# Attention scores with two heads side by side in the two row halves of TensorE, and two-bank maxima and exponentials

### Which function is being tuned?

```python
# layer 0: masked self-attention, cross-attention to 77 tokens, MLP
s = einsum('bqhd,bkhd->bhqk', q, k) * scale          # q, k with rope; 16 heads of 8
a = softmax(where(mask, s, min), axis=-1)
x = x + gate * (einsum('bhqk,bkhd->bqhd', a, v) @ attn_out_W)
x = x + gate * (cross_attention(ln(x), ctx) @ co_W)  # mask over the 77 keys
x = x + gate * mlp(ln(x))
# layer 1: one-head attention, router, three experts, gate
# layer 2: cross-attention to the 77 tokens
x = x + cross_attention(ada_ln(x), ada_ln(ctx)) @ Wp
# layer 3: self-attention without a mask, cross-attention, MLP
```

### Which lines change?

Each head gets its own 64-row half of the array: row 0 (or 64) holds a mask row, 48 rows the products and 3 rows the maxima's parts. Two heads are computed by two matmuls, one for each half, into two neighbouring banks. Such a pair of banks is one step for VectorE's maximum (one reduction over both, save in the masked attention, which keeps one for each bank) and for ScalarE's exponential. In the masked attention the exponential's product is cut further, into 64 rows by 64 columns, and so is the addition of the mask, for which a second copy of it with its halves swapped is made by DMA. The maxima's parts of a group of four heads are turned by one product of 72 columns in place of four of 12. Maxima and exponentials may each hold two pairs of banks (before: three banks each, out of the same seven), and three groups of exponentials may wait for `pv` (before: two). The key tile is half as large, its constant rows are loaded by DMA and no longer written by ScalarE, and the query and key stacks and rows come in one DMA for each half. The order of steps is computed anew with other constants.

```diff
-STACK = 2 * HD * COMBOS
-MASKROW = STACK
-MROW = STACK + 1
-ROWS = MROW + 6
+HALF = P // 2
+SROW = 1
+STACK = HD * COMBOS
+MROW = SROW + STACK
+ROWS = MROW + 3
...
-NSLOT = 2
+NSLOT = 3
+MAXW, MAXROWS, MAXCOLS = 16, 48, 72
...
-BANKS, MAX_BANKS, EXP_BANKS, PV_BANKS = 7, 3, 3, 1
+BANKS, MAX_PAIRS, EXP_PAIRS, PV_BANKS = 7, 2, 2, 1
...
-        ks = shared("ks", [P, 2, G, T], BF16)
+        ks = shared("ks", [P, G, T], BF16)
...
+            def pair(step):
+                return bank_all[:, BANK[step]:BANK[step] + 2, :]
...
-                def exp(k, s, a, hg, t):
+                def exp(k, s, a, hg, p):
...
-                    act.activation(pr[0:K, 4 * (group % NSLOT) + t % 4, :], bank(k)[0:K, :], ACT.Exp, scale=SCALE).then_inc(act_done, 1)
+                    at = 4 * (group % NSLOT) + 2 * (p % 2)
+                    act.activation(pr[0:K, at:at + 2, :], pair(k)[0:K, :, :], ACT.Exp, scale=SCALE).then_inc(act_done, 1)
...
-                def max(k, s, a, hg, t):
+                def max(k, s, a, hg, p):
...
+                    if a == 0:
+                        for e in range(2):
+                            ins = dve.tensor_tensor_reduce(b[:, e, :], b[:, e, :], mask_q[:, qb, :], 1.0, -3e38, ALU.add, ALU.max, dst[:, e, g, qb:qb + 1])
+                        ins.then_inc(dve_done, 1)
+                    elif a in SELF:
+                        dve.tensor_reduce(dst[:, :, g, qb], b[:, :, :], AX.X, ALU.max).then_inc(dve_done, 1)
                     else:
-                        dve.tensor_reduce(dst[:, t, :, :].rearrange("p g e -> p (g e)"),
-                                          b[:, 0:4 * NK].rearrange("p (h n) -> p h n", h=4), AX.X, ALU.max).then_inc(dve_done, 1)
+                        dve.tensor_reduce(dst[:, :, :, 2 * p:2 * p + 2],
+                                          b[:, :, 0:4 * NK].rearrange("p e (g t n) -> p e g t n", g=2, t=2), AX.X, ALU.max).then_inc(dve_done, 1)
...
-                    dve.tensor_copy(mrow[s][32 * (hg % 2):32 * (hg % 2) + 12, :], bank(k)[:, :].bitcast(BF16)[32 * (hg % 2):32 * (hg % 2) + 12, 0:T]).then_inc(dve_done, 1)
+                    dve.tensor_copy(mrow[s][:, hg % 2, :], bank(k)[:, :].bitcast(BF16)[0:MAXROWS, 0:P]).then_inc(dve_done, 1)
...
-                        g, e, qb = 2 * hg + t // 8, t // 4 % 2, t % 4
-                        ins = pe.matmul(b[:, :], qs[s][0:R, g, qb * P:(qb + 1) * P], ks[s][0:R, e, g, :], start=True, stop=True)
+                        g, qb = 2 * hg + p // TB, p % TB
+                        for e in range(2):
+                            r = HALF * e
+                            ins = pe.matmul(b[:, e, :], qs[s][r:r + MROW, g, qb * P:(qb + 1) * P], ks[s][r:r + MROW, g, :], start=True, stop=True)
                     else:
-                        for g in range(2):
-                            ins = pe.matmul(b[:, g * 2 * NK:(g + 1) * 2 * NK], qs[s][0:R, 2 * hg + g, t * P:(t + 1) * P],
-                                            ksc[s][0:R, 2 * hg + g, :, :].rearrange("p e n -> p (e n)"), start=True, stop=True)
+                        for n in range(4):
+                            g, t = 2 * hg + n // 2, 2 * p + n % 2
+                            for e in range(2):
+                                r = HALF * e
+                                ins = pe.matmul(b[:, e, n * NK:(n + 1) * NK], qs[s][r:r + MROW, g, t * P:(t + 1) * P], ksc[s][r:r + MROW, g, :], start=True, stop=True)
...
-                    for t in range(TB):
-                        ins = pe.transpose(b[32 * (hg % 2):32 * (hg % 2) + 12, t * P:(t + 1) * P], mp[s][:, hg % 2, t].rearrange("p g c e -> p (g c e)"), identb[:, :])
-                    ins.then_inc(pe_done, 1)
+                    pe.transpose(b[0:MAXCOLS, 0:P], mp[s][:, hg % 2, :], identb[:, :]).then_inc(pe_done, 1)
...
-                    if a in SELF:
-                        ins = pe.matmul(b[:, :], ks[s][0:ROWS, e, g, kb * P:(kb + 1) * P], qs[s][0:ROWS, g, :], start=True, stop=(a != 0))
-                        if a == 0:
-                            ins = pe.matmul(b[:, :], identb[:, :], mask_k[:, kb, :], start=False, stop=True)
+                    if a == 0:
+                        for e in range(2):
+                            r = HALF * e
+                            for c in range(2):
+                                pe.matmul(b[HALF * c:HALF * (c + 1), e, :], ks[s][r:r + ROWS, g, kb * P + HALF * c:kb * P + HALF * (c + 1)], qs[s][r:r + ROWS, g, :], start=True, stop=False)
+                        for e in range(2):
+                            r = HALF * e
+                            for c in range(2):
+                                m = mask_k if c == e else mask_s
+                                ins = pe.matmul(b[HALF * c:HALF * (c + 1), e, :], identb[r:r + HALF, r:r + HALF], m[r:r + HALF, kb, :], start=False, stop=True)
                     else:
-                        ins = pe.matmul(b[0:NK, :], ksc[s][0:ROWS, g, e, :], qs[s][0:ROWS, g, :], start=True, stop=True)
+                        for e in range(2):
+                            r = HALF * e
+                            if a in SELF:
+                                ins = pe.matmul(b[:, e, :], ks[s][r:r + ROWS, g, kb * P:(kb + 1) * P], qs[s][r:r + ROWS, g, :], start=True, stop=True)
+                            else:
+                                ins = pe.matmul(b[0:NK, e, :], ksc[s][r:r + ROWS, g, :], qs[s][r:r + ROWS, g, :], start=True, stop=True)
```

More of the change, by code:

```diff
@@ L101, with pairs @@
 }
-def tiles(a):
-    return 16 if a in SELF else 4
+def pairs(a):
+    return 8 if a in SELF else 2
 def of(s, *steps):
@@ L225 @@
 TABLE = {"exp": 1, "l1_exp": 1, "router_exp": 1, "gate": 1, "expert_h": 2, "gate_h": 2, "mlp_h": 3}
-BANKS, MAX_BANKS, EXP_BANKS, PV_BANKS = 7, 3, 3, 1
+BANKS, MAX_PAIRS, EXP_PAIRS, PV_BANKS = 7, 2, 2, 1
+NEVER = 1e9
+ROW_MODES = {"pv": 1, "max": 2, "exp": 2, "weigh": 4}
+SWITCH = .1
 WARM, WARM_FIRST = .22, 24
-TABLE_LOAD, TABLE_KEPT = 1.3, -155.5521
+TABLE_LOAD, TABLE_KEPT = 1.3, -1.50017
 RUN_OF = {("mlp_h", 0): True, ("mlp_h", FC - 1): False, ("gate_h", None): True, ("expert_h", 2 * E - 1): False}
-EAGER = {"chain": 0.402302, "rows": 0.079655, "max": 0.045613, "exp": 0.067963, "pv": -0.094917, "tables": 0.167988}
-URGE = ((1.48002, 0.56757, -0.01121, -0.28919, 0.53438, 0.18988, -0.51151, -1.49688),
[3 rows of a table removed]
+EAGER = {"chain": 0.40078, "rows": 0.07052, "max": 0.04413, "exp": 0.23641, "pv": -0.10578, "tables": 0.00799}
+URGE = ((1.5141, 0.48529, 0.1658, -0.07911, 0.40372, 0.3728, -0.92824, -2.23214),
[3 rows of a table added]
+OWN = {"rows": (0.06869, 0.14797, 0.30799, -0.14277, -0.04924),
+       "max": (0.10579, 0.06542, 0.35359, 0.08551, -0.07128),
+       "exp": (-0.03202, 0.347, -0.0559, 0.15083, -0.04946),
+       "pv": (-0.27949, 0.07082, -0.29505, -0.41475, -0.14311)}
+SAME = 0.00457
 CLOSING, CORE_PHASE = ("attn_out", "mlp_add", "l1_add"), {0: 0, 1: 1, 2: 4, 3: 5, 4: 6}
-FAIR, CAP = 0.0018983, 75.05742
+FAIR, CAP = 0.0018750, 54.13403
 class Order:
@@ L251, in __init__, with mode_of, turn @@
         self.pv_banks, self.pv_bank, self.pv_after = [None] * PV_BANKS, {}, {}
-        self.fill = {}
+        self.fill, self.mode = {}, 0
+    def mode_of(self, item):
+        return 3 if item[1:3] == ("exp", 0) else ROW_MODES.get(item[1], 0)
+    def turn(self, item):
+        return SWITCH if STEPS[item[1]][0] == "pe" and self.mode_of(item) != self.mode else 0.
     def holds(self, item):
@@ L266, in before @@
         if kind == "max":
-            a, hg, t = rest
+            a, hg, p = rest
             first = [me("sp", "stack", a, 0, hg // 2)] + ([me("sp", "stack", a, 1, hg)] if a in SELF else [me("sp", "ctx_stack", CL[a])] + ([me("pool", "bias", 2)] if a == 2 else []))
             second = []
-            if len(self.maxima) >= MAX_BANKS:
-                first.append(("dve", self.maxima[-MAX_BANKS]))
-            if t == 0 and len(self.rows[lane]) >= 2:
+            if len(self.maxima) >= MAX_PAIRS:
+                first.append(("dve", self.maxima[-MAX_PAIRS]))
+            if p == 0 and len(self.rows[lane]) >= 2:
                 second.append(("pool", self.rows[lane][-2]))
@@ L275, in before @@
         if kind == "exp":
[L276 to L280, removed]
+            a, hg, p = rest
+            first, second = [me("sp", "max_rows", a, hg), ("dve", (1, "e2_out", 2)), ("sp", (1, "mask_swap"))], []
+            if len(self.exps) >= EXP_PAIRS:
+                first.append(("act", self.exps[-EXP_PAIRS]))
+            if hg % 2 == 0 and p == 0:
                 free = [self.known([dep] if dep else []) for dep in self.pv_banks]
@@ L286, in before @@
                 second.append(me("act", "v", a))
-            if t % 4 == 0 and len(self.groups) >= NSLOT:
+            if p % 2 == 0 and len(self.groups) >= NSLOT:
                 second.append(("pe", self.groups[-NSLOT]))
@@ L291, in before @@
             a, hg, kb = rest
```

(94 more changed lines are left out.)

144 lines of the change are left out of this document (69 added, 75 removed), and 6 rows, old and new, of the table URGE.

### What does the profiler show before the change?

The page is one execution under the profiler, slowest core; times in us unless marked ns, Lnnn a source line. Parts: engine busy times, 40 slices in busy tenths (PEclk is TensorE's granted clock), DMA queues, the critical chain, the costliest instruction groups (busy, mean ns, idle before and its releaser), DMA issues.

```text
span 968.4 us, 15733 instructions
## 1 busy us (share of the span) xinstructions
PE 927.7 (96%) x5130; PEld 417.1 (43%) x5130; DVE 704.5 (73%) x1933; ACT 550.0 (57%) x1033; POOL 146.9 (15%) x388
## 2 busy tenths in 40 slices
PE   8979999999999999999999998999999999999998
PEld 8833533434334344444444544334333434324443
DVE  5688888879888757644454666899699998885742
ACT  5014554654656657684437362377576776686573
POOL 1022002002010012210111120022001112022210
PEclk7878999999999999999999998999999999999999
DMA  8040322013120113000020234012422141004301
GB/s 314 33 114 25 79 68 74 21 43 103 37 83 18 50 33 105 3 8 1 1 67 6 67 91 112 7 47 89 104 73 63 38 116 25 2 19 121 80 3 33
DMA packets 66324, 57.50 MB, mean 59 GB/s; under 512 B 19407, under 2 KB 63427, under 8 KB 65988
## 3 DMA queue, kind: packets, MB, share of 16 engines
q1 hardware_dynamic: 64996, 54.73, 19.9%
q10 hardware_dynamic: 1248, 1.77, 0.5%
HBM read 31.01 MB, written 24.49 MB: 57 GB/s over the span
## 4 chain that ended last, share of the span: by engine, by line
PE 83%; DVE 9%; issue 3%; ACT 2%; DMA 1%; POOL 0%; SPq 0%; ACTq 0%; DVEq 0%; POOLq 0%
PE pv_bank L1552 16%; PE bank L1530 11%; PE bank L1507 11%; PE bank L1532 6%; PE bank L1534 4%; PE bank L1663 3%; PE bank L1658 3%; PE bank L1611 3%; PE bank L1510 3%; PE bank L1612 3%; PE bank L1645 2%; PE bank L1577 2%; PE bank L1518 2%; DVE mx L1286 2%; PE bank L1480 2%
## 5 line engine op out<-in xcount | busy, mean ns | idle before, releaser
L1031 ACT ACTIVATE pr<-bank 128x512 f32<-128x512 f32 (+1 forms) x704 | 371.1, 601 | 150.0 <-PE bank L1532 98.4
L1283 DVE CUSTOM_DVE_ANT_0 bank<-bank,mask_q 128x512 f32<-128x512 f32 x256 | 170.7, 714 | 30.9 <-PE bank L1507 29.3
L1286 DVE TENSOR_REDUCE mx<-bank 128x1 f32<-128x512 f32 x256 | 161.3, 681 | 29.6 <-PE bank L1507 28.8
L1530 PE MATMUL bank<-qs,ks 103*128 103x512 bf16 x512 | 177.5, 385 | 3.5 <-DMA qs<-mrow 2.8
L1507 PE MATMUL bank<-ks,qs 97*128 97x512 bf16 x512 | 165.8, 394 | 8.2 <-issue 7.8
L1552 PE MATMUL pv_bank<-pr,va 128*32 128x512 f32 x1024 | 136.7, 607 | 0.2
L1532 PE MATMUL bank<-mask_k,identb 128*128 128x512 bf16 x256 | 98.4, 384 | 0.0
L1288 DVE TENSOR_REDUCE mx<-bank 128x4 f32<-128x308 f32 x192 | 81.2, 469 | 19.5 <-PE bank L1510 18.9
L1530 PEld LDWEIGHTS bank<-qs,ks 103*128 103x128 bf16 x512 | 46.3, 98 | 113.5 <-ACT pr L1031 37.4
L1507 PEld LDWEIGHTS bank<-ks,qs 97*128 97x128 bf16 x512 | 47.1, 99 | 98.7 <-issue 27.5
L927 POOL CAST mp<-mx 128x16 bf16<-128x16 f32 x80 | 16.4, 205 | 476.6 <-DVE mx L1283 176.1
(11 more groups left out here) (223 smaller groups left out, 1228.1 us busy)
## 6 DMA issues: line engine op xcount, KB each, us to landing
qs<-q_parts SPq DMA_DIRECT2D x40, 384.0 KB, 4.7
q_parts<-xn SPq DMA_DIRECT2D x20, 384.0 KB, 2.6
ks<-k_parts SPq DMA_DIRECT2D x64, 96.0 KB, 2.3
q_parts<-xn SPq DMA_DIRECT2D x20, 256.0 KB, 2.2
k_parts<-u SPq DMA_DIRECT2D x8, 384.0 KB, 2.4
q_parts<-u SPq DMA_DIRECT2D x20, 128.0 KB, 2.1
qs<-mrow SPq DMA_DIRECT2D x160, 6.0 KB
late<-late_w SPq DMA_DIRECT2D x1, 2432.0 KB, 14.5
```

The lines of the kernel that those rows point to most:

```text
L1031: act.activation(pr[0:K, 4 * (group % NSLOT) + t % 4, :], bank(k)[0:K, :], ACT.Exp, scale=SCALE).then_inc(act_done, 1)
L1283: dve.tensor_tensor_reduce(b[:, :], b[:, :], mask_q[:, qb, :], 1.0, -3e38, ALU.add, ALU.max, dst[:, qb, g, e:e + 1]).then_inc(dve_done, 1)
L1286: dve.tensor_reduce(dst[:, qb, g, e:e + 1], b[:, :], AX.X, ALU.max).then_inc(dve_done, 1)
L1530: ins = pe.matmul(b[:, :], ks[s][0:ROWS, e, g, kb * P:(kb + 1) * P], qs[s][0:ROWS, g, :], start=True, stop=(a != 0))
```

### What were the times without the change?

| what | before |
|---|---|
| median of 3 runs | 969.01 us (965.54 to 971.4) |
| profiled execution, span | 968.4 us |
| busy: TensorE / VectorE / ScalarE / GpSimd | 927.7 / 704.5 / 550.0 / 146.9 us |
| chain that ended last, by engine | PE 83%, DVE 9%, issue 3%, ACT 2% |
| the same, largest lines | `pv` L1552 16%, `exp` L1530 11%, `max` L1507 11%, mask L1532 6% |
| granted TensorE clock, 0 to 100 us / 100 to 500 us | 0.80 / 1.00 of full speed |

### Faster or slower?

The edit saved 4.1% of the run time.

The changed kernel took 929.85 us (median of 4 runs, 923.87 to 932.7) against 970.02 us for the kernel before in the same comparison: 0.9594 of it, 95% interval 0.955 to 0.9638. The kernel before was measured again beside each group of experiments (963.86 and 967.71 us), so the experiments are compared by their ratios to it.

A forecast was written before the change was run, and what follows sets the result against it. TensorE was taken to bound the kernel, busy 928 of 968 us. 969 less 175 of its work, plus 40 for mode changes and 30 for new waits, gave 864 us; predicted 862 us, between 818 and 915.

The forecast's parts named there:

- new waits: With pairs out of seven banks, fewer independent steps are in flight; 30 us added.
- 175 us of TensorE's work: Score and mask products run two at once, saving about 160 us; turning the maxima in one product saves 15 us.
- changes of mode: At some 400 changes between full, half and quarter array, about 0.1 us each is lost: 40 us.
- VectorE is busy 92.9 of 100 us: In the last self-attention VectorE is busy 92.9 us of 100, so it becomes the next limit.
- VectorE's saving by the two-bank reductions: VectorE's two-bank reductions save only the fixed part of an instruction, perhaps 40 us of 704.
- way to the other side: Weight loads and queue order serialise the array's halves; mode changes add cost, near 1000 us; slower by over 0.5%: 0.06.

### Why the prediction had the direction right and the size wrong

The forecast was 862 us, between 818 and 915; measured were 929.85 us, 0.9594 of the kernel before. The kernel became faster because two products now run at once in TensorE's two row halves. It stayed slower than forecast because TensorE then waits, mainly for VectorE and ScalarE, which read the banks that it fills. Its long gaps grew by 86 us, where the forecast gave new waits 30, and 47 of these 86 go when both readers' work is cut to a small part. The lower clock that came with the gaps added 29 us, where the forecast had none.

The gaps and the clock's share are worked out from the starts of TensorE's products in the traces. A gap is the time from the end of a product's columns to the start of the next; a long gap has 0.15 us or more, a small one less.

**The main cause of the gain, forecast and shown.** Two products in the two row halves run at once, and TensorE bounded the kernel. The forecast took 175 us of TensorE's work away; the traces show 184 us less at the full clock (807 to 623 us). With both heads' products sent to the same half, everything else equal, 167 of these came back and the kernel took 1156 us.

**The changes of mode, forecast and about right.** The forecast put 40 us on changes of mode, that is between the full array, its halves and its quarters, 0.1 us at each of some 400. With `pv`'s column groups counted as a mode, the trace has 416 more changes than before (354 to 770). The small gaps that stand at one rose from 31 us (317 gaps) to 67 us (646 gaps), about 0.1 us each, while all small gaps together grew by 27 us, to 103. The Trainium skill says in "TensorEngine Tiling (Array Packing)", Key Properties, that a change of tiling mode drains TensorE. The trace agrees in that these gaps stand there.

**The new waits, the term that was mis-sized.** The step that failed is the one from "VectorE is busy 92.9 of 100 us" to 30 us of new waits. It named one reader as the next limit, and ScalarE had no term. It also put VectorE's saving by the two-bank reductions at 40 us, and they saved 19 (413.2 to 394.3 us). TensorE's long gaps grew by 86 us. A bank comes free when its reader is done, and the change halved what TensorE does for a pair of banks but not what VectorE and ScalarE do: their busy time fell by 42 and 48 us only (704.5 to 662.9, 550.0 to 501.9). Where TensorE fills a pair in 0.22 us and ScalarE reads six pairs in 5.61 us, a pair started every 0.9 us.

That the readers hold TensorE up is shown: with VectorE's maxima of the self-attentions and ScalarE's exponentials reading 64 of 512 columns, the order of steps and TensorE's work unchanged, the kernel took 860.85 us, 0.8895 of before, and the long gaps fell from 146 to 99 us. That is 47 of the 86 us. Halving the maxima or the exponentials alone gave 0.9413 and 0.9475 and left the long gaps at 140 and 148 us, since the wait moves to the other reader: with the exponentials halved, TensorE's waits for the masked maxima rose from 7.0 to 14.8 us. With the readers taking one bank at a time again the kernel took 0.9762, so the wide instructions bring some 16 us of the gain, through the readers' time and not through TensorE.

VectorE alone would not have given the size. A stretch can't be shorter than the busy time of any engine in it, but the last self-attention did not come down to that. These are its stretches before and after, from the first of VectorE's maxima to the last (busy time of TensorE's products, TensorE's weight loads, VectorE, ScalarE, GpSimd; clock, DMA share, GB/s):

```profile
587.00:861.10 274.10, 269.25 (x1549) 103.75 (x1548) 236.45 (x496) 174.79 (x329) 36.79 (x120) 0.98 0.20 53
```

```profile
547.90:814.00 266.10, 233.22 (x1449) 76.58 (x1447) 217.63 (x347) 155.28 (x182) 35.74 (x107) 0.90 0.25 63
```

Steps of other parts are mixed into both. The stretch became 8 us shorter and still was 48 us longer than VectorE's work in it. TensorE was busy 233 us there, at a granted clock of 0.90, and waited for one reader and then for the other. The Trainium skill says in "TensorEngine Tiling (Array Packing)", PSUM Bottleneck, that tiling makes TensorE faster but not the emptying of PSUM. The trace agrees: TensorE's columns fell by 184 us, the busy time of the two readers by 42 and 48.

**The lower clock, which the forecast left out.** TensorE was granted 1.2 in place of 2.4 GHz for 133 us of the span, before the change for 61; its work took 50 us longer for it, against 21. With idle products put into the gaps the mean granted clock rose from 0.929 to 0.966, that cost fell back to 21 us, and the kernel took 0.9467, some 12 us less. So the lower clock came with the gaps, and by this run it is the smaller cost; that only 12 of the 29 us show in the time was not followed up.

**The forecast's way to the other side, two halves one after the other "near 1000 us",** did not happen. When it was made to happen the kernel took 1156 us, since the clock fell as well.

Together: 184 us taken from TensorE, less 86 of longer gaps, 29 of lower clock and 27 of small gaps, leave the 42 us that the spans show (968.4 to 926.2). Against the forecast's terms, waits cost 56 us more and the clock 29, while TensorE's work and the small gaps came out 9 and 13 us better.

Not tried alone were the new order of steps, the number of pairs of banks in flight (for which the forecast's 30 us also stood), the third group of exponentials and the DMAs for each half. And with both readers cut to 64 columns the long gaps still were 99 us, against 60 before the change: what holds these 39 us (the number of pairs, the way between engines, the transfers of the rows, the start) is open.

### What carries over to other kernels?

When an engine that bounds the kernel gets half its work taken away, take the floor of each stretch from the other engines' busy time there, and add the clock that the first engine can lose when it starts to wait (29 us here). The floor is only a lower bound where several readers take turns: one stage here stayed 48 us above it. Packing two products into the array pays only as far as the readers of PSUM can follow, so make their instructions wider in the same step, and look for a reader whose work can shrink too. Test two readers that share the banks together: relieving one shows only the other.

### What did the runs show of the hardware that was not expected?

TensorE's granted clock fell although TensorE had hardly a pause. With both heads' products in one row half, the longest gap between 890 and 1000 us was 0.61 us (worked out from the starts), and TensorE was busy 99 of 100 us between 900 and 1000 us. The granted clock there was 0.56, against 1.00 at 98.7 of 100 us busy (700 to 800 us) in the kernel before, whose score products used 97 and 103 rows in place of 49 and 52. Over the whole run the mean was 0.820, and the lower level held for 418 of 1158 us. In this run the products that left half the rows idle cost twice: they did not share the array, and the clock was lower. That the idle rows are the reason is not shown; what exactly the chip looks at was not tested.
